# One fused kernel on one core: the identity joins W later, rows and weights are fetched ahead of x, and two engines get opening programs of their own

**Profiler page.** How to read it: one execution, slowest core, us unless ns; L and a number is a source line. 1 busy time by engine, 2 the same in 40 slices (tenths; PEclk the granted TensorE clock), 3 DMA queues, 4 the chain that set the end, 5 groups by cost and what they waited for, 6 DMA issues and landing times.

```text
span 699.0 us, 10466 instructions
## 1 busy us (share of the span) xinstructions
PE 561.9 (80%) x2928; PEld 446.8 (64%) x2928; DVE 455.8 (65%) x1149; ACT 319.8 (46%) x545; POOL 356.4 (51%) x351
## 2 busy tenths in 40 slices
PE   0057668999759995899949997599958999999893
PEld 0035645788539873688727885388736887688672
DVE  2184687679636993579926796369945699756432
ACT  0244346355614573155723557145742557444331
POOL 4543291369506691087803695057920878018332
PEclk9999889999979998899979999799997999999998
DMA  7977027385666478283782857646692827333465
GB/s 224 244 205 172 0 79 237 91 168 153 173 188 110 103 186 235 79 154 90 194 250 49 166 144 179 188 79 132 164 238 95 170 70 160 67 62 76 83 118 116
DMA packets 63096, 99.42 MB, mean 142 GB/s; under 512 B 11304, under 2 KB 15912, under 8 KB 63056
## 3 DMA queue, kind: packets, MB, share of 16 engines
q0 software_dynamic: 18560, 33.57, 29.9%
q1 hardware_dynamic: 35280, 48.64, 21.9%
q10 hardware_dynamic: 9216, 16.78, 6.6%
HBM read 65.42 MB, written 33.55 MB: 142 GB/s over the span
## 4 chain that ended last, share of the span: by engine, by line
PE 51%; DVE 16%; DMA 10%; SPq 8%; issue 7%; POOL 4%; ACT 2%; POOLq 0%; DVEq 0%; ACTq 0%
PE y L566 22%; DMA bd_col<-in_L_cond_down_b 8%; PE front_ps L667 6%; PE front_ps L589 5%; SPq L331 5%; DVE x L1083 4%; PE front_ps L612 4%; DVE xd L1076 3%; PE front_ps L578 2%; DVE xu L1069 2%; DMA xn<-in_x 2%; DVE x2f L1211 2%; PE y L710 2%; PE front_ps L597 2%; POOL x2l L494 2%
## 5 line engine op out<-in xcount | busy, mean ns | idle before, releaser
L475 POOL TENSOR_TENSOR norm<-norm 128x1 f32<-128x1 f32 x64 | 59.9, 935 | 235.3 <-DVE norm L1235 235.3
L494 POOL TENSOR_TENSOR x2l<-x2f,x2h 128x512 fp32r<-128x512 f32 x64 | 96.5, 1559 | 41.2 <-DVE x2f L1211 34.8
L578 PE MATMUL front_ps<-ident,x 128*128 128x128 f32 x256 | 40.7, 311 | 95.4 <-DVE x L1083 95.4
L566 PE MATMUL y<-wth,x2h 128*128 128x512 f32 x256 | 100.8, 394 | 10.1 <-DVE wtl L1177 10.1
L578 PEld LDWEIGHTS front_ps<-ident,x 128*128 128x128 f32 x256 | 34.8, 161 | 105.2 <-DVE x L1083 65.8
L566 PE MATMUL y<-wth,x2l 128*128 128x512 f32 x256 | 100.7, 393 | 0.0
L566 PE MATMUL y<-wtl,x2h 128*128 128x512 f32 x256 | 100.5, 393 | 0.0
L458 POOL TENSOR_TENSOR xd<-xn 128x512 f32<-128x512 f32 x64 | 93.0, 1669 | 9.8 <-DVE x L1083 5.5
L482 POOL DMA_DIRECT2D out<-o_sb x64 | 77.8, 1262 | 21.1 <-ACT o_sb L898 15.4
L1227 DVE BATCH_NORM_STATS2 stats<-y 128x6 f32<-128x512 f32 x64 | 44.3, 693 | 54.9 <-PE y L566 54.9
L1211 DVE SCALAR_TENSOR_TENSOR x2f<-alb,small,front_ps 128x128 f32<-128x128 f32 x256 | 70.8, 341 | 1.8 <-POOL x2l L494 0.5
(11 more groups left out here) (120 smaller groups left out, 1137.1 us busy)
## 6 DMA issues: line engine op xcount, KB each, us to landing
xn<-in_x SPq DMA_DIRECT2D x32, 512.0 KB, 5.7
out<-x ACTq DMA_DIRECT2D x64, 256.0 KB, 4.2
out<-o_sb POOLq DMA_DIRECT2D x64, 256.0 KB, 5.7
xu<-in_x SPq DMA_DIRECT2D x24, 512.0 KB, 4.4
xu<-in_x POOLq DMA_DIRECT2D x24, 512.0 KB, 8.2
wn<-in_L_cond_weight SPq DMA_DIRECT2D x8, 1024.0 KB, 6.5
xu<-in_x SPq DMA_DIRECT2D x8, 256.0 KB
wd<-in_L_cond_down_w SPq DMA_DIRECT2D x8, 256.0 KB, 10.5
```

The source lines that it names most:

```text
L475: pool.tensor_tensor(rstd[:, r:r + 1], ve[:, r:r + 1], minus_half[:, :], ALU.pow).then_inc(rstd_ready, 1)
L494: ins = pool.tensor_tensor(x2l[q][:, k, half(h)], x2f[:, k % 2, half(h)], x2h[q][:, k, half(h)].bitcast(F32), ALU.subtract)
L566: ins = mm(dst, lhs, rhs, start=first and q == 0, stop=last and q == len(parts) - 1, skip_group_check=True)
L578: ins = pe.transpose(pair[:, k * 2 * P + j * P:k * 2 * P + (j + 1) * P], x1[q][:, k, 2 * c + j, :], ident[:, :])
```

**Old kernel.**

| what | us |
|---|---|
| time, median of 3 runs (lowest, highest) | 701.68 (700.23, 702.43) |
| the profiled execution's own time | 700.6 |
| its span | 699.0 |
| busy: PE, PEld | 561.9, 446.8 |
| busy: DVE, POOL, ACT | 455.8, 356.4, 319.8 |
| granted TensorE clock, mean, share of full speed | 0.949 |
| VectorE idle ahead of `add_identity` (L1094) until bd_col landed | 53.6 in 6 waits |
| TensorE idle ahead of the x transposes (L578) until `diffuse` (L1083) ended | 95.4 in 9 waits, the longest 36.0 |
| starts of `down_through_w` (L612) on the chain that ended last | 62.31, 130.41, 211.58, 375.34, 456.93, 538.81, 608.43 |

**Reference program.**

```python
# each layer is added to its input
# L0: diffusion with reflected borders
lap_x = yp_x[:, :, :-2] - 2.0 * y + yp_x[:, :, 2:]
lap_y = yp_y[:, :-2, :] - 2.0 * y + yp_y[:, 2:, :]
x = x + zX * lap_x + zY * lap_y + zR * x * (1.0 - x)
# L1: pooling under a mask
attn_in = tanh(einsum('bsd,da->bsa', x, W1) + b1)
p = softmax(where(mask, einsum('bsa,a->bs', attn_in, v)[:, None, :], NEG_INF))
x = x + einsum('bjl,bld->bjd', p, x) / cnt[..., None]
# L2: linear layer; weight and bias by subject
x = x + einsum('bnh,boh->bno', x, weight[subject_id]) + bias[subject_id]
# L3: adapter of width 128, then a layer norm
z = relu(einsum('bsh,bhk->bsk', x, Wd) + bd)
y = x + einsum('bsk,bkh->bsh', z, Wu) + bu
x = x + layernorm(y) * g + b
```

**Modification.**

`add_identity(m)` moves from ahead of `times_x(m, 3)` to behind `subtract_mean(n, q, 0)`, just ahead of `mask_scores(m, 0)`. In SyncE's steady list `load_linear` and `load_scale` now come ahead of all four `load_x`; before they stood behind the first two. In the first step, which has only a batch m, POOL alternates `add_below` and `left_and_right` chunk by chunk, where it had all four `add_below` first. The scalar engine takes `reflect`, `scale_rows`, `keep_x1t` and `centre` chunk by chunk there, where it had all four `reflect` first. The work is the same.

```diff
--- before.py
+++ after.py
@@ -372,12 +372,10 @@
             def load(n, q):
 
                 load_rows(n)
-                load_x(n + 1, 0)
-                load_x(n + 1, 1)
                 load_linear(n)
                 load_scale(n, q)
-                load_x(n + 1, 2)
-                load_x(n + 1, 3)
+                for c in range(NC):
+                    load_x(n + 1, c)
 
             load_x(0, 0)
             load_constants()
@@ -496,6 +494,11 @@
                 ins.then_inc(x2l_ready, 1)
 
             def program(b, n, m, q):
+                if n is None and b is None:
+                    for c in range(NC):
+                        add_below(m, c)
+                        left_and_right(m, c)
+                    return
                 if b is not None:
                     root(b, 1)
                 if m is not None:
@@ -903,6 +906,19 @@
                               x3[:, t % XB, :]).then_inc(base_stored[t % XB], 16)
 
             def program(b, n, m, q):
+                if n is None and b is None:
+                    for c in range(NC):
+                        reflect(m, c)
+                        scale_rows(m, c)
+                        if c > 0:
+                            keep_x1t(m, 1 - q, c - 1)
+                        centre(m, c)
+                    hidden(m, 0)
+                    keep_x1t(m, 1 - q, 3)
+                    round_up(m, 1 - q)
+                    hidden(m, 1)
+                    round_bias(m, 1 - q)
+                    return
                 if n is not None:
                     small_exps(n)
                     row_exps(n)
@@ -1329,7 +1345,6 @@
                 if n is not None:
                     rest_z(n, 1)
                 if m is not None:
-                    add_identity(m)
                     times_x(m, 3)
                     diffuse(m, 1 - q, 3)
                     take_mask(m)
@@ -1337,6 +1352,7 @@
                     moments(n, 0)
                     subtract_mean(n, q, 0)
                 if m is not None:
+                    add_identity(m)
                     mask_scores(m, 0)
                     mask_scores(m, 1)
```

**Forecast.** The prediction took a transfer, not an engine, to bound the kernel where the change acts. It summed 701.7 - 53.6 (wait) - 5 (warmer TensorE) - 5 (opening) = 638 us, 8 times in 10 between 626 and 655.

**Outcome.** New time over old: 0.9238, so faster.

| | before | changed |
|---|---|---|
| time, median (lowest, highest), us | 700.95 (698.75, 702.43) | 647.56 (646.22, 648.14) |
| ratio to before, 95% interval | | 0.9238 (0.9207 to 0.9268) |
| span of the profiled execution, us | 699.0 | 645.5 |
| granted TensorE clock, mean | 0.949 | 0.975 |
| VectorE idle ahead of the identity | 53.6 us in 6 waits | none listed |

The kernel became 53.4 us faster. The timeline of the changed kernel around the last diffusion chunk of a batch answers the earlier trace rows.

What follows compares the result with a forecast made beforehand.

Steps and rivals of the forecast that it cites:

- The wait goes: VectorE at the identity, ahead of the last diffusion chunk: nearly all of 53.6 us of waiting for bd_col should go.
- Why it goes: Moved identity lets the last chunk run at once; W, issued near 258.5, lands near 270, ahead of the moved identity.
- A warmer TensorE, 5 us: TensorE's eight transposes after the wait took 1.97 us; staying warm was estimated to gain 5 us.
- The opening gives 5 us: Opening: first chunk starts some 7 us earlier, but reflections and POOL's additions wait for earlier centres; 5 us gain expected.
- The cross-check with the last period: Last period, without the wait or x loads, takes 69.6 us against 81.9 before it; five such would give 12.3 each.
- x chunks arriving late, the way to a slower kernel: x chunks issued 16 us later delay next batch's additions: about 11 us in six batches, 708 us; chance of slower 0.02.

**Why the prediction was right on the whole, and where it missed.**

The main cause of the outcome is a wait on the chain. VectorE works its list in order. Its list had the addition of the identity to W ahead of the last diffusion chunk, and that addition waited for bd_col, the last of four transfers that bring W and its companions: 10.1 to 10.5 us in five batches and 2.3 us in a sixth. TensorE, whose next transposes need that chunk, stood idle along with it. Over the kernel that was 53.6 us of VectorE's time, and the kernel became 53.4 us faster (700.95 to 647.56). That the two numbers meet is luck: a faster TensorE added some 9 us to the gain, and longer stalls at two jumps of VectorE's loop took 9.0 away.

- **The wait goes: right, and its size too.** The prediction said that nearly all of the 53.6 us would go. VectorE has no idle time at the identity in the trace of the changed kernel, and TensorE's idle time ahead of the transposes, outside the opening, went from 52.5 us to none. Moving the identity alone gave 646.9 us, with 3 us of waiting left at a place where it cost 0.16.
- **Why it goes: only half told.** The prediction named the move of the identity as the main thing and the earlier fetch as a help: it let W's group land 11.5 us after its issue, ahead of the moved identity. The group landed 6.6 us after its issue (245.12 to 251.7), ahead of the identity's old place too. Fetching W ahead of x, with the identity in its old place, gave 646.89 us. bd_col is then issued 7.5 us before VectorE comes to the identity and lands in time. Either edit is enough, and they do not add.
- **A warmer TensorE, 5 us: right in kind, too small.** The transposes behind the old wait fell from 1.97 to 1.09 us. A period is the time from the product of W with the adapter's weights of one batch to that of the next. Periods without a jump of VectorE's loop got 11.5 to 12.1 us shorter, with some 10 of that from the wait. With VectorE's loop written out, so that no jump is left, the stretch between the first and the last start of that product took 483.6 us where it took 546.1: 62.5 less, of which 53.6 are the wait. The other 8.9 are put down to the clock: in a period with the wait the granted clock was 0.94 and TensorE was busy for 69.4 to 70.1 us; in a period without wait and jump the clock was 1.00 and the same work took 67.6. No run set the clock apart. The prediction's own cross-check, five periods at 12.3 us, comes to 61.5 us, which left 7.9 and not 5 for this term.
- **The opening gives 5 us: the first step that failed.** It gives nothing that can be told from zero: the opening programs alone took 701.34 us against 702.11 (ratio 0.9951 to 1.0004). The first chunk was scaled 5.4 us sooner, at 18.86. But each reflection now waited for the centre of the chunk before, and in POOL's list the last addition stood behind work on the third chunk that needs that chunk's reflection (30.08 us). So the last addition was issued at 34.26 us instead of 24.45 and landed at 45.2, and the last diffusion ended at 51.5 as against 51.7. The prediction saw this effect and undersized it. The order of the additions isn't all of it either: with the four reflections first again and the last addition back at 24.27 us the diffusion still ended at 50.7, as the scalar engine's list puts the copy of TensorE's transposes ahead of the next centre. In that trace the chunks came 6.7 us apart, where they came about 5.4 apart before.
- **The cross-check with the last period: a term was missing.** The prediction took the last period, 69.6 us, as what a period without the wait would be, and its sum had no price for VectorE's loop. The last period has no jump back in it; two of the middle ones do. The steps in the middle are a loop on every engine. At its two jumps back VectorE stalled 1.56 and 1.37 us there before, inside TensorE's slack (it idled 0.23 us), and 4.16 and 4.03 in the changed kernel. There TensorE idled 2.64 and 2.50 us, and behind the first it ran at a granted clock of 0.50 for 2.6 us. With VectorE's program written out and everything else kept, the kernel took 638.55 us. So 9.0 us of the gain were lost to two jumps. The forecast of 638 us is close to what the kernel takes without them, and that by luck, as two faults in its sum cancel: 5 us for the opening that are not there, and some 4 us too few for the clock.
- **x chunks arriving late, the way to a slower kernel: did not come.** The time from issue to landing did grow, by the profile's median from 5.7 to 10.9 us for xn. The chunks now go out back to back; whether that is the reason was not tried. They are needed a stage later, and a period without a jump still takes 69.6 us. The price put on this rival was also off: six new waits of 11 us against the 53.6 won would give 714 us and not 708, since the sixth wait was one of 2.3 us and not of 10.

The Trainium skill (Runtime: NRT & Kernel Launch, Instruction fetch mechanics) says that a taken branch to a target outside the sequencer's two-page window forces a DMA fetch of the target page before execution goes on. The traces agree with that rule: VectorE, with ready operands, stood still for up to 4.16 us at its jump and not at all with the loop written out, and the instruction queue q14 of the profile went from 28 packets to 21. No run here shows where the jump's target lay.

**What to carry to other kernels.**

On an engine that works in order, an instruction that waits for a transfer belongs behind everything that doesn't need it, just ahead of its first reader; or the transfer belongs earlier. Check which of the two already suffices before counting both. When a wait of several us leaves the chain, look at what it was hiding: here the stalls at a loop's jump grew from about 1.5 to about 4 us once it was gone, probably because transfers were now in flight there. And a period taken as a model for the others must hold the same events, jumps included. In an opening, follow the last chunk and not the first through every engine's list.

**What the runs showed of the hardware that was not expected.**

- A jump back of VectorE's loop cost 1.35 to 1.65 us of standstill with the DMA share at 0.00 and 3.73 to 4.16 us with transfers in flight (share 0.48 to 0.62). Written out, the same instructions had no gap.
- bd_col, 0.5 KB, took 10.0 us from issue to landing (median) in the kernel before and 4.9 in the changed one. Before, the DMA share was 0.94 in the 12 us up to one of its landings (266 to 278 us); in the changed kernel it was 0.77 in the 7 us around one of its transfers (245 to 252 us).
- Two stalls of 4.1 us on VectorE cost 9.0 us of time although TensorE had slack: behind them TensorE idled 2.64 and 2.50 us, and after the first it worked at its lower level, 1.2 GHz (granted clock 0.50), for another 2.6 us.
